# Adding u times D on VectorE at the end of a scan sum instead of on TensorE at its start

### Which function is being tuned?

```
def selective_scan(u, delta, A, B, C, D):
    def step(h, inp):
        d_t, B_t, C_t, u_t = inp
        dA = jnp.exp(d_t[..., None] * A)
        h = dA * h + (d_t * u_t)[..., None] * B_t[:, None, :]
        y = jnp.einsum('bdn,bn->bd', h, C_t)
        return (h, y)
    ...
    return jnp.moveaxis(ys, 0, 1) + u * D
...
y = selective_scan(xs, delta, A, B, C, D)
y = y * jax.nn.silu(res)
```

### Which lines change?

The diagonal matrices, their making and the two matmuls that opened each of the 16 sums are gone; the first unit's matmul now opens the sum. When a sum is finished, VectorE runs one scalar_tensor_tensor for each half of the channels, u = u * D + sum, and then one tensor_tensor, u = gate * u, which waits for both. TensorE waits for the second scalar_tensor_tensor before it opens the next sum; the output projection waits for the product with the gate, as before.

```diff
-        Ddiag = sb("Ddiag", [P, NL, HF, P])
...
-                def start_y(l, x_, c):
-
-                    for f in range(HF):
-                        nc.tensor.matmul(ps[:, 2 + f, :], Ddiag[:, l, f, :], u[x_][:, f, c * BANK:(c + 1) * BANK], start=True, stop=False)
-
...
-                            pe.wait_ge(dve_done, at(dve_of, p, f"gated{before[1]}{l}{before[0]}"))
-                            start_y(l, x_, c)
+                            pe.wait_ge(dve_done, at(dve_of, p, f"summed1{before[1]}{l}{before[0]}"))
...
-                            ins = nc.tensor.matmul(ps[:, 2 + f, :], ident[:, :], slot(hC, k)[:, f, :], start=False, stop=n == N - 1)
+                            ins = nc.tensor.matmul(ps[:, 2 + f, :], ident[:, :], slot(hC, k)[:, f, :], start=n == 0, stop=n == N - 1)
...
-                    start_y(l, 0, 0)
...
-            for l in range(NL):
-                for f in range(HF):
-                    nc.vector.tensor_scalar(Ddiag[:, l, f, :], ident[:, :], D_s[:, l, f:f + 1], None, ALU.mult).then_inc(dve_const, 1)
...
-                        nc.vector.tensor_tensor(halves(u[x_], c), halves(gate[x_], c), ps[:, 2:2 + HF, :], ALU.mult).then_inc(dve_done, 1)
+                        for f in range(HF):
+                            half = u[x_][:, f, c * BANK:(c + 1) * BANK]
+                            nc.vector.scalar_tensor_tensor(out=half, in0=half, scalar=D_s[:, l, f:f + 1], in1=ps[:, 2 + f, :],
+                                                           op0=ALU.mult, op1=ALU.add).then_inc(dve_done, 1)
+                        own(f"summed1{c}{l}{x_}")
+                        nc.vector.tensor_tensor(halves(u[x_], c), halves(gate[x_], c), halves(u[x_], c), ALU.mult).then_inc(dve_done, 1)
```

More of the change, by code:

```diff
@@ L83, in dve_layer @@
                 + of(0, f"delta0{l}", f"du0{l}", f"delta1{l}", f"du1{l}")
-                + [f"gated{c}{l}{x}" for x in pair for c in range(NC)] + both(f"h{l}"))
+                + [f"{n}{c}{l}{x}" for x in pair for c in range(NC) for n in ("summed0", "summed1", "gated")] + both(f"h{l}"))
     def pe_layer(l):
@@ L964, in _ @@
             nc.vector.tensor_copy(rwT[:, :], ps[:, 1, 0:E]).then_inc(w_ready, 1)
-            dve.wait_ge(dve_const, 3 + 2 * len(inside) + NL * HF + 1)
+            dve.wait_ge(dve_const, 3 + 2 * len(inside) + 1)
             for p in range(0, NB // 2):
```

### What does the profiler show before the change?

One profiled execution on the slowest core, in us unless ns is written; L12 is line 12 of the kernel. 1 busy time (PEld: TensorE's weight loads), 2 busy tenths in 40 slices (PEclk: granted clock), 3 DMA queues, 4 the chain that ended last, 5 costly groups with the idle time before them and its releaser, 6 DMA issues.

```text
span 1471.1 us, 16302 instructions
## 1 busy us (share of the span) xinstructions
PE 1324.0 (90%) x5376; PEld 817.8 (56%) x5376; DVE 1129.1 (77%) x1351; ACT 1024.8 (70%) x1784; POOL 909.0 (62%) x574
## 2 busy tenths in 40 slices
PE   5879999978999987999986999999599999789997
PEld 3345655435555536777632565553355555467774
DVE  3589999658999947856554999996599998487563
ACT  3678988467888854555466988875688986555554
POOL 1168888326889845565502888880388888545652
PEclk9989999988999997999998999999799999889998
DMA  5112222012232310000001232320133322000000
GB/s 157 33 50 87 97 90 94 15 33 58 89 96 88 94 36 0 1 1 0 1 29 32 83 90 94 94 72 0 32 86 94 93 87 72 0 1 1 1 1 29
DMA packets 52006, 77.60 MB, mean 53 GB/s; under 512 B 6257, under 2 KB 18514, under 8 KB 51922
## 3 DMA queue, kind: packets, MB, share of 16 engines
q1 hardware_dynamic: 51922, 76.56, 17.4%
HBM read 73.92 MB, written 2.62 MB: 52 GB/s over the span
## 4 chain that ended last, share of the span: by engine, by line
PE 56%; POOL 24%; DVE 8%; ACT 7%; issue 4%; SPq 0%; DMA 0%; POOLq 0%; DVEq 0%; ACTq 0%
POOL hs L429 22%; PE ps L866 19%; PE ps L757 14%; PE ps L709 7%; PE ps L774 3%; PE ps L811 2%; PE ps L789 2%; PE ps L692 2%; PE ps L742 2%; DVE hs L1054 2%; POOL last L425 2%; ACT dBu L464 1%; ACT dBu L466 1%; PE ps L858 1%; PE ps L672 1%
## 5 line engine op out<-in xcount | busy, mean ns | idle before, releaser
L429 POOL TENSOR_TENSOR hs<-hs,work 128x1024 f32<-128x1024 f32 x256 | 607.9, 2376 | 65.4 <-DVE hs L1054 56.6
L757 PE MATMUL ps<-hs,ident 128*128 128x512 f32 x1024 | 491.9, 605 | 15.4 <-POOL hs L429 15.3
L551 ACT ACTIVATE tok<-work,A_s 128x512 f32<-128x512 f32 x512 | 341.6, 714 | 76.5 <-DVE hs L1054 67.4
L540 ACT ACTIVATE dBu<-sp,BT 128x256 f32<-128x256 f32 x768 | 330.9, 494 | 36.0 <-DVE sp L1026 36.0
L709 PEld LDWEIGHTS ps<-ident,dBu 128*128 128x128 f32 x2048 | 239.9, 142 | 143.7 <-issue 115.9
L1054 DVE TENSOR_TENSOR_SCAN hs<-tok,ps 128x512 f32<-128x512 f32 x256 | 298.3, 1207 | 25.6 <-PE ps L709 17.5
L1054 DVE TENSOR_TENSOR_SCAN hs<-tok,last,ps 128x512 f32<-128x512 f32 x256 | 313.4, 1266 | 5.1 <-PE ps L709 4.6
L709 PE MATMUL ps<-ident,dBu 128*128 128x128 f32 x2048 | 268.2, 274 | 12.9 <-ACT dBu L540 11.3
L434 POOL TENSOR_TENSOR glo<-dBu,ghi 128x512 fp32r<-128x512 f32 x144 | 189.3, 1315 | 143.4 <-ACT ghi L607 143.4
L757 PEld LDWEIGHTS ps<-hs,ident 128*128 128x128 f32 x1024 | 177.1, 191 | 167.2 <-issue 134.5
L866 PE MATMUL ps<-xhi,w_parts 128*128 128x512 f32 x576 | 195.6, 421 | 2.5 <-ACT dBu L615 2.2
(11 more groups left out here) (146 smaller groups left out, 1249.6 us busy)
## 6 DMA issues: line engine op xcount, KB each, us to landing
work<-C_rows SPq DMA_DIRECT2D x256, 256.0 KB, 3.1
tok<-in_L_attn_x SPq DMA_DIRECT2D x4, 512.0 KB, 5.3
w_s<-in_L_ffn_w SPq DMA_DIRECT2D x2, 1024.0 KB, 9.0
out<-tok SPq DMA_DIRECT2D x4, 512.0 KB, 3.4
dBu<-in_L_attn_in_proj_w SPq DMA_DIRECT2D x1, 512.0 KB
C_rows<-hs SPq DMA_DIRECT2D x8, 64.0 KB, 1.9
w_s<-in_L_ffn_sw SPq DMA_DIRECT2D x3, 128.0 KB, 4.4
dBu<-in_L_attn_out_proj_w SPq DMA_DIRECT2D x1, 256.0 KB
```

The lines of the kernel that those rows point to most:

```text
L429: nc.gpsimd.tensor_tensor(slot(hC, k), slot(hs, k), Cn[:, k % DEEP, :].unsqueeze(1).broadcast_to([P, HF, BANK]), ALU.mult).then_inc(hC_rea ...
L540: act.activation(dBu[:, k % DEEP, b * HF * P:(b + 1) * HF * P], duT[x_][c][:, b // 2, b % 2, :], ACT.Copy, scale=BT[:, x_, c * BLOCKS + b, ...
L551: act.activation(slot(dA, k)[:, f, :], delta[x_][:, f, c * BANK:(c + 1) * BANK], ACT.Exp, scale=A_s[:, l, f, n:n + 1]).then_inc(dA_ready, 1)
L757: ins = nc.tensor.matmul(ps[:, 2 + f, :], ident[:, :], slot(hC, k)[:, f, :], start=False, stop=n == N - 1)
```

### How long did it take before?

| | |
|---|---|
| time, median of 3 runs | 1475.75 us (1473.25 to 1476.07) |
| the profiled execution, time and span | 1472.93 us, 1471.1 us |
| TensorE matmul busy | 1324.0 us, 90% |
| VectorE busy | 1129.1 us, 77% |
| ScalarE busy | 1024.8 us, 70% |
| GpSimd busy | 909.0 us, 62% |
| chain that ended last | PE 56%, POOL 24%, DVE 8%, ACT 7%, issue 4% |
| the same by line | POOL L429 22%, PE L866 19%, PE L757 14%, PE L709 7%, PE L742 under 1% |

### What was expected?

TensorE, VectorE and GpSimd were taken as full at about 2.6 us a unit, so only the 16 sum ends counted. About 0 at eight, plus 3.8 and 5.2 us, less 0.9 us setup, gave +8 us: 1484 us, 1474 to 1491.

### Did it help?

The edit cost 1.3% of the run time.

The changed kernel took 1494.14 us (median of 4 runs, 1491.58 to 1496.68) against 1475.91 us for the kernel before (4 runs): ratio 1.0127, 95% interval 1.0105 to 1.0148. That is 18.2 us slower. The profiled execution took 1491.58 us, with a span of 1489.8 us.

The account below looks back on a forecast made before the run.

Parts of the forecast that it names:

- The gate product waits for GpSimd: At inner sum ends the product ends after GpSimd's; next recurrence 2.3 us later, about 1 us left two units on.
- Sums that lead into a second token half: At eight sum ends the delay is won back from later waits on TensorE, leaving about 0.
- The four sum ends that lead into the next element: These go on at GpSimd's pace and keep 0.95 us each, 3.8 us in all.
- The four ends of a scan: With only the projection behind them, these sum ends lose 1.3 us each, 5.2 us in all.
- The four openings that start a scan: TensorE's opening matmuls there, 2 us each, lie in idle time.
- VectorE has 1.25 us more a sum: One 1.22 us pass becomes two half passes, some 1.3 us together, and a full pass of about 1.15 us.
- Setup saves 0.9 us: In the setup the change saves 0.9 us.
- The way to the other side: Product does not wait for GpSimd: 12 inner ends cost 0.9 us less each, about 1473 us; over 0.2% faster had 0.14.
- The openings' 2 us: TensorE's saving per removed opening, to come through at eight sum ends if the gate product does not wait for GpSimd.

### Why was the prediction wrong?

The prediction was 1484 us (1474 to 1491), 8 us slower; the kernel took 1494.14 us, 18.2 us slower. The direction and the mechanism at the sum's end were right, the size was not. Two steps made it too small. Eight sum ends were to win the delay of the gate product back from later waits, and kept 5.8 us of it. And TensorE's clock was put at nothing, where it cost 8.9 us. Against that, 5.2 us forecast at the ends of the scans did not come.

**The main cause.** The new gate product, u = gate * u, reads both operands from SBUF and waits until GpSimd's running product is done: it took 1.96 to 2.11 us at 12 of 16 sum ends, 1.22 to 1.23 us at the four where GpSimd is idle. With the intermediate sum kept in PSUM, and the rest the same but for one later wait of TensorE for that product, the product took 1.22 us and the kernel 1477.79 us, ratio 1.0025 instead of 1.0127. So 1% of the 1.27% hangs on that wait, directly and by the idle time that it gave TensorE. The second cause is TensorE's granted clock, which is lower in places where the removed matmuls had kept the engine busy: with useless matmuls in their place and the wait left in, the kernel took 1483.77 us, ratio 1.0054; with both, 1474.34 us, ratio 1.0002. The two shares overlap: behind the sum ends the clock fell only with the wait there and the matmuls gone.

Point by point, in the spans of the profiled executions (+18.7 us):

- *The gate product waits for GpSimd; the next recurrence starts 2.3 us later and about 1 us is left two units on.* Right. It took 3.33 us from the closing's start to the next recurrence instead of 1.13, so 2.2 us, and two units on 0.94 us was left (145.72 against 143.56, less the 1.22 us by which the closing itself came later).
- *Sums that lead into a second token half win that back from waits on TensorE later on: eight at about 0.* This step failed. They kept 0.74 and 0.71 us each. The one large wait that VectorE has behind the first of them, 0.74 us for TensorE's transposes, is as long in the changed kernel, 0.77 us. At that unit TensorE also transposes the next block of VectorE's input, and both engines come to it later by the same delay. In the last sum of a scan there is no such block, and before as after no wait of VectorE is over 0.2 us until the sum is closed. Neither was a store of slack: of the 0.94 us only 0.2 us was won back, mostly from a wait of 0.17 us in the unit behind.
- *The four sum ends that lead into the next element keep 0.95 us each.* Right in size: 0.91, of which 0.88 are the product's wait. Nothing sets them apart from the eight, though: each inner end keeps about what its product waits (0.75 us at the eight, 0.88 here). With the eight above, 9.45 us where 3.8 was forecast.
- *The four ends of a scan lose 1.3 us each.* This failed, by 5.2 us: they lose nothing. From the last sum end of a first layer to the next scan it is 64.19 us before and 64.15 after, and 63.88 in both in the second pair. While VectorE closes the last sum of the second element, TensorE projects the first element's output, and VectorE must wait for that: 2.21 us before, 0.77 us after. The longer closing fell into that wait; VectorE's next instruction starts 3.43 or 3.44 us behind the closing's start at all four ends, before and after.
- *The four openings that start a scan lie in idle time*, so leaving them out changes nothing. This failed, by 4 us. They lay in idle time, but behind some 13 us without work, where TensorE is at the lower of its clocks, and their work brought the clock back: to 1.00 at 0.8 to 2.7 us behind VectorE's copy of the scan's first transposes, and without them at 11.2 to 14.2 us; with useless matmuls in their place it was about 3 us. Over the first 18 us the mean is 0.61 to 0.69 instead of 0.83 to 0.96, eight transposes take 1.97 us instead of 1.09, and the first recurrence starts 4.68 us after the copy instead of 3.81 (4.06 in the fourth scan). The four starts took 219.9 to 220.3 us together in the three kernels without matmuls there, and 212.6 to 215.9 in the three with matmuls there, the kernel before among them.
- *The clock was not in the sum at all.* Beside the four starts it cost time behind inner sum ends. The wait for GpSimd made TensorE idle 0.96 us where it idles 0.21 us without it, and a little later another 1.1 to 1.25 us; behind three of the 12 inner sum ends the granted clock then fell (0.88 instead of 1.00 over 14 us), four matmul rows took 3.58 to 3.66 us instead of 1.98, and the sum 1.6 to 1.7 us longer: 4.9 us. With either the wait or the missing matmuls undone, none of the 12 fell in the profiled execution.
- *VectorE has 1.25 us more a sum.* Close: the two half passes took 1.40 us, and 1.44 with the short wait behind them, where 1.3 was estimated, and the full pass 1.22 to 1.23 us where GpSimd was idle, for 1.15. That is 1.45 us more a sum.
- *Setup saves 0.9 us.* The first scan started 0.4 us earlier. No run fixes this term: the same stretch took 81.1 to 83.4 us in the other kernels without the diagonal matrices, 83.07 before.
- *The way to the other side: without the wait for GpSimd, 1473 us.* That was tried, by keeping the intermediate in PSUM: 1477.8 us; 1474.3 us with the starts of the scans mended too. The openings' 2 us did not come through as a gain on top. Leaving them out with nothing added gave 1.43 us an inner sum end, for TensorE works without a break behind a sum end and the opening is part of that path. But the path over VectorE and GpSimd beside it is as long with the extra pass, 46.3 us either way, so the pass took just that back; with both, it was 46.5.

The sum, redone from what was measured: 9.45 us kept at the inner ends from waits for GpSimd, 4.9 us of clock behind three sum ends, 4.0 us of clock at the starts, -0.4 and +0.7 us elsewhere, 18.7 us.

What stays open: which of the inner sum ends lose the clock. They were the second sum end in the first scan and the first in the second and the fourth; TensorE's idle times behind the nine others are the same (0.20 or 0.21, 0.95 to 0.97, and 1.11 or 1.25 us). The mean granted clock of the timed runs of the changed kernel was 0.940 to 0.943, lowest in the longer ones, so other executions may have had more such falls than the one that was profiled.

### What carries over to other kernels?

Before work moves to VectorE beside a busy GpSimd, look at where each operand lies: a pass with one operand in PSUM took 1.22 us here, the same pass with both in SBUF 2 us while GpSimd multiplied, and the wait hit the engine that was full. Matmuls that lie in idle time are not always free to remove; read the granted clock of the stretch behind them, with and without. And before slack is counted as room to win time back, ask whether it stands at a fixed place in the loop and comes again whatever the delay in front of it, as the wait behind TensorE's extra transposes did, or is really empty, as VectorE's 2.21 us at the end of a scan were. Where two engines' paths run side by side behind the same event, the gain of shortening one and the cost of lengthening the other do not add up; the longer path is the time.

### What did the runs show of the hardware?

- Useless work made a kernel faster: 38 us of matmuls into banks that are overwritten took it from 1494.14 to 1483.77 us.
- Behind some 13 us without work TensorE's granted clock was 0.50. With four matmul rows following on eight transposes it was at 1.00 within 0.8 to 2.7 us of VectorE's copy; with 2.65 us of idle time in their place, only after 11.2 to 14.2 us. Behind inner sum ends, idle times of 0.96 and 1.1 to 1.25 us with one unit's transposes between them came with a fall in three of 12 cases; at most 0.21 and 1.1 to 1.25 us, with the gate product in PSUM and no openings either, in none of 12.
- A VectorE tensor_tensor of 128x1024 that has to wait for GpSimd ends 1.1 us behind the end of GpSimd's record (140.59 against 139.50; 187.76 against 186.67; 1.08 or 1.09 us in all 12 cases), while its own length is 1.23 us. The profile counts the wait as its busy time: the product is recorded with 1.97 us, and no idle time stands in front of it beyond the 0.03 us that it has at a scan's end as well.
